# A chunked delta-rule attention stage: 32-row block inverses and a four-step solve against 64-row inverses and a two-step solve

**Trace summary.** How to read it: one execution, slowest core, us unless ns; L and a number is a source line. 1 busy time by engine, 2 the same in 40 slices (tenths; PEclk the granted TensorE clock), 3 DMA queues, 4 the chain that set the end, 5 groups by cost and what they waited for, 6 DMA issues and landing times. The chain is left out here.

```text
span 1890.9 us, 33763 instructions; the slowest of 8 cores (1870.3 to 1890.9 us)
## 1 busy us (share of the span) xinstructions
PE 1573.8 (83%) x13962; PEld 1397.5 (74%) x13962; DVE 1321.4 (70%) x1584; ACT 694.0 (37%) x1429; POOL 928.1 (49%) x677
## 2 busy tenths in 40 slices
PE   0247689998989898989989998989898997687785
PEld 0125679897989897978879897979798986375474
DVE  7757775968696878686685968786969752563553
ACT  1353142442434343322242443434333222463462
POOL 6316061838383948453261938473839233520611
PEclk9856585877787887776685877777778667797897
DMA  1030000000000000100000000000000003100000
GB/s 34 17 108 6 1 4 1 5 3 3 1 7 1 7 19 3 69 6 6 3 4 2 4 3 3 6 3 2 7 1 6 1 4 113 53 1 1 0 1 8
DMA packets 19161, 24.98 MB, mean 13 GB/s; under 512 B 4528, under 2 KB 15322, under 8 KB 18498
## 3 DMA queue, kind: packets, MB, share of 16 engines
q1 hardware_dynamic: 18146, 22.49, 3.7%
q10 hardware_dynamic: 864, 0.33, 0.1%
HBM read 15.67 MB, written 7.14 MB: 12 GB/s over the span
## 5 line engine op out<-in xcount | busy, mean ns | idle before, releaser
L827 PE MATMUL ps_main<-delta_w,delta_invt 32*32 32x64 f32 x4096 | 376.6, 274 | 6.8 <-DVE delta_w L563 4.3
L827 PEld LDWEIGHTS ps_main<-delta_w,delta_invt 32*32 32x32 f32 x4096 | 362.5, 156 | 15.5 <-issue 14.6
L994 ACT ACTIVATE delta_u<-ps_main 32x512 f32<-32x512 f32 x256 | 150.4, 588 | 607.4 <-PE ps_main L827 607.4
L1218 DVE TENSOR_TENSOR delta_w<-delta_w,ps_main 32x512 f32<-32x512 f32 x192 | 130.3, 686 | 296.1 <-PE ps_main L810 295.3
L810 PE MATMUL ps_main<-delta_u,delta_am 32*32 32x64 f32 (+2 forms) x3072 | 322.1, 302 | 0.0
L810 PEld LDWEIGHTS ps_main<-delta_u,delta_am 32*32 32x32 f32 (+2 forms) x3072 | 311.8, 167 | 13.4 <-issue 13.3
L1073 POOL TENSOR_TENSOR delta_rotated<-delta_xqk,cs 128x1024 f32<-128x1024 f32 x104 | 273.4, 2629 | 17.8 <-ACT delta_xqk L950 12.3
L1062 POOL TENSOR_SCALAR delta_rn<-delta_ss 128x2 f32<-128x2 f32 (+1 forms) x64 | 15.8, 246 | 481.0 <-ACT delta_sq L926 478.1
L770 PE MATMUL ps_front<-delta_kr 64*128 64x128 f32 x1024 | 95.5, 345 | 96.6 <-DVE delta_am L1152 90.5
L770 PEld LDWEIGHTS ps_front<-delta_kr 64*128 64x128 f32 x1024 | 84.6, 248 | 103.3 <-DVE delta_am L1152 96.7
L1130 POOL TENSOR_TENSOR delta_qm<-delta_qm,delta_decay 128x1024 f32<-128x1024 f32 x40 | 117.9, 2972 | 87.6 <-ACT delta_qm L967 87.6
(11 more groups left out here) (288 smaller groups left out, 2985.7 us busy)
## 6 DMA issues: line engine op xcount, KB each, us to landing
scratch_cs_s<-setup_turns SPq DMA_DIRECT2D x1, 2048.0 KB, 11.9
cs<-scratch_cs_s SPq DMA_DIRECT2D x1, 2048.0 KB, 7.8
kept_wqkv<-in_wqkv SPq DMA_DIRECT2D x2, 768.0 KB
wh<-in_Wh SPq DMA_DIRECT2D x2, 640.0 KB, 8.1
scratch_rows_s<-setup_rows SPq DMA_DIRECT2D x2, 640.0 KB
delta_rows<-scratch_rows_s SPq DMA_DIRECT2D x16, 80.0 KB
scratch_o_s<-delta_inter SPq DMA_DIRECT2D x10, 128.0 KB, 1.7
scratch_gate_s<-setup_gate SPq DMA_DIRECT2D x2, 512.0 KB, 3.8
```

The lines of the kernel that those rows point to most:

```text
L827: mm = nc.tensor.matmul(pmv[b][rows_k, i, :], invt[rows_k, :, b * M + place(i)], w_[b][rows_k, i, :], start=True, stop=True)
L994: nc.scalar.activation(u_[b][rows_k], pmv[b][rows_k], ACT.Copy).then_inc(u_copied[k], 1)
L1218: nc.vector.tensor_tensor(w_[b][rows_k], w_[b][rows_k], pmv[b][rows_k], ALU.add).then_inc(r_ready[k - 1], 1)
```

**Old kernel.**

| | before |
|---|---|
| time, median of 3 (lowest to highest) | 1893.97 us (1888.82 to 1897.88) |
| profiled execution, its own time | 1892.67 us |
| its span | 1890.9 us |
| TensorE matmul busy | 1573.8 us (83%), 13962 records |
| VectorE busy | 1321.4 us (70%) |
| ScalarE busy | 694.0 us (37%) |
| GpSimd busy | 928.1 us (49%) |
| mean granted TensorE clock, slowest core | 0.762 |
| TensorE busy from 1100 to 1500 us (400 us) | 185.09 + 189.46 us |
| VectorE busy in the same 400 us | 147.32 + 160.62 us |
| idle of TensorE on VectorE's decayed key products (line 1152), 240 to 1500 us | 68.4 us in 14 waits |
| granted clock 1013.7 to 1034.2 us (middle of a solve) | 0.51 |
| granted clock 1035.2 to 1047.3 us (its end and what follows) | 1.00 |

**Task.**

```python
def step(S, inp):
    q_t, k_t, v_t, b_g, b_beta = inp
    S = S * jnp.exp(b_g)[..., None, None]
    kv = jnp.einsum('mbhk,mbhkv->mbhv', k_t, S)
    dv = (v_t[None] - kv) * b_beta[..., None]
    S = S + k_t[..., :, None] * dv[..., None, :]
    o_t = jnp.einsum('mbhk,mbhkv->mbhv', q_t, S)
    return (S, o_t)
_, ys = jax.lax.scan(step, S0, (qt, kt, vt, gt, bt))
mode_w = jax.nn.softmax(mode_logits, axis=-1)
o = jnp.einsum('tmbhv,hm->bthv', ys, mode_w)
gate = jax.nn.sigmoid((x @ Wg).reshape(B, T, H, DV))
return (o * gate).reshape(B, T, H * DV) @ Wo
```

**Patch.**

- The solve. 32x32 inverses are still made on VectorE. Then TensorE joins two of them into a 64-row inverse (`blocks_across`, `join_blocks`: 64 matmuls of 32x32 by 32 columns each, with ScalarE copies between), and the solve has two steps of 64 rows instead of four of 32.
- The outputs. The weights of the modes are put on the values before the solve instead of on the solved rows behind it; queries are scaled by the decay since the start of the chunk (`log_since_start`, `fade_queries`), and the product with the state, the product with the solved rows and the sum over modes go into one accumulation whose result is transposed (`outputs`). The products of queries with the state, their gate product and their sum over modes are gone, and with them the transposes in the mixing stage behind.
- The state holds 64 rows a mode compactly (two modes of a pair in the partition halves), without the zero blocks of before. Keys, not the solved rows, are multiplied by the decay to the end of the chunk (`fading_keys`).
- The decay is written where the decayed key products go, and VectorE takes the query products straight from PSUM; `less_state` is on VectorE in every round that meets a state, with the gate product in PSUM.
- The order of work on every engine is new, and projections run three rounds ahead instead of two.

```diff
+R = 64
+NR = C // R
+GM = 3 * M + PAIRS
...
-def less_state(nc, eng, q, m, w_, v_, gate):
-    ops = nc.vector if m.full else nc.gpsimd
-    eng.wait_ge(q["v_copied"], nth(m.r, L - 1))
-    for b in range(L):
-        eng.wait_ge(q["ks_copied"], nth(m.k, b))
-        ops.tensor_tensor(w_[b][:], w_[b][:], over(gate[:, b, 0:M], DV), ALU.mult).then_inc(q["ks_scaled"], 1)
-        eng.wait_ge(q["ks_scaled"], nth(m.k, b))
...
+        pm4 = ctx.enter_context(nc.psum_tensor("ps_main", [P, L, M * DV], F32))
+        pm = [pm4[:, b] for b in range(L)]
+        pmv = [p.rearrange("p (m v) -> p m v", m=M) for p in pm]
+        pf = [ctx.enter_context(nc.psum_tensor(f"ps_front{k}", [P, W], F32)) for k in range(2)]
         pfm = [p[:].rearrange("p (m c) -> p m c", m=M) for p in pf]
+        across_ps, joined_ps = [pm4[:, 2 * k:2 * k + 2].rearrange("p b (u s) -> p (b u) s", s=Q) for k in range(2)]
+        ks_lane = [pm4[:, b // 2 * 2:b // 2 * 2 + 2, b % 2 * PAIRS * DV:(b % 2 + 1) * PAIRS * DV]
+                   .rearrange("p e (g v) -> p e g v", g=PAIRS) for b in range(L)]
+        o_ps = [pf[j][:, 0:C] for j in range(L // 2)]
...
+        qg = [sb(f"qg{b}", [P, PAIRS, C]) for b in range(L)]
         am4 = [sb(f"am{k}", [P, L, M, C]) for k in range(2)]
         am = [[a[:, b] for b in range(L)] for a in am4]
-        qm = [sb(f"qm{b}", [P, M, C]) for b in range(L)]
-        decay = [sb(f"decay{b}", [P, M, C]) for b in range(L)]
+        qm = [[sb(f"qm{k}_{b}", [P, M, C]) for b in range(L)] for k in range(2)]
...
+        invn = blk_room[:, 0:Q * Q].rearrange("p (s u) -> p s u", u=L * M)
+        across = terms[:].rearrange("p (u s) -> p u s", s=Q)
+        kt = [sb(f"kt{b}", [P, M, DK]) for b in range(L)]
...
+        state = [sb(f"state{b}", [P, PAIRS, DV]) for b in range(L)]
+        faded = [sb(f"faded{b}", [P, PAIRS, DV]) for b in range(L)]
...
+            def log_since_start(n):
+                for b in range(L):
+                    take_room(b % 2, q["gx_ready"], nth(n.f, b))
+                    for i in range(M):
+                        own = slice(i % 2 * DK, (i % 2 + 1) * DK)
+                        mm = nc.tensor.matmul(pfm[b % 2][own, i // 2, :], selb[:, place(i), 0:DK],
+                                              rows_t[n.r % 2][:, b, :], start=True, stop=True)
+                    mm.then_inc(q["gx_ps"], 1)
...
+            def blocks_across(m):
+                pe.wait_ge(q["invt_ready"], m.r + 1)
+                for half in range(2):
+                    for j in range(L * M // 2):
+                        for pair in range(2):
+                            up, low = slice(2 * pair * Q, (2 * pair + 1) * Q), slice((2 * pair + 1) * Q, (2 * pair + 2) * Q)
+                            u = (pair + half) % 2 * (L * M // 2) + j
+                            mm = nc.tensor.matmul(across_ps[low, u, :], am4[m.r % 2][up, u // M, u % M, low],
+                                                  invn[up, :, u], start=True, stop=True)
+                mm.then_inc(q["across_ps"], 1)
+            def join_blocks(m):
+                pe.wait_ge(q["across_copied"], 2 * (m.r + 1))
+                for half in range(2):
+                    for j in range(L * M // 2):
+                        for pair in range(2):
+                            up, low = slice(2 * pair * Q, (2 * pair + 1) * Q), slice((2 * pair + 1) * Q, (2 * pair + 2) * Q)
+                            u = (pair + half) % 2 * (L * M // 2) + j
+                            mm = nc.tensor.matmul(joined_ps[up, u, :], across[low, u, :], invt[low, :, u],
+                                                  start=True, stop=True)
+                mm.then_inc(q["joined_ps"], 1)
...
+            def keys_with_state(n):
+                last = ROUNDS[n.r - 1]
                 for b in range(L):
-                    wait_apart(pe, u_copied[k - 1], nth(m.r, b), apart)
+                    pe.wait_ge(q["s_done"], nth(last.s, b))
+                    if b % 2 == 0:
+                        pe.wait_ge(q["s_done"], nth(last.s, b + 1))
                     for i in range(M):
-                        mm = nc.tensor.matmul(pmv[b][rows_k, i, :], am[m.r % 2][b][0:k * Q, place(i), rows_k],
-                                              u_[b][0:k * Q, i, :], start=True, stop=True)
-                    mm.then_inc(a_ps[k - 1], 1)
+                        own = slice(i % 2 * DK, (i % 2 + 1) * DK)
+                        mm = nc.tensor.matmul(ks_lane[b][:, i % 2, i // 2, :], kr[n.r % 2][b][own, i // 2, :],
+                                              state[b][own, i // 2, :], start=True, stop=True)
+                    mm.then_inc(q["ks_ps"], 1)
...
             def times_inverse(m, k):
-                rows_k = slice(k * Q, (k + 1) * Q)
+                rows_k = slice(k * R, (k + 1) * R)
                 for b in range(L):
                     if k == 0:
-                        if m.full:
-                            wait_apart(pe, q["qs_copied"], nth(m.f, b), apart)
-                        if m.r > 0 and not m.meets:
-                            wait_apart(pe, q["o_ready"], nth(ROUNDS[m.r - 1].f, b), apart)
-                        wait_apart(pe, q["w_ready"], nth(m.r, b), apart)
+                        if b == 0:
+                            wait_apart(pe, q["joined_copied"], 2 * (m.r + 1), apart)
+                            wait_apart(pe, q["placed"], NQ * (m.r + 1), apart)
+                        if m.meets:
+                            wait_apart(pe, q["w_ready"], nth(m.k, b), apart)
+                        else:
+                            wait_apart(pe, q["vm_ready"], nth(m.r, b), apart)
                     else:
-                        wait_apart(pe, r_ready[k - 1], nth(m.r, b), apart)
+                        wait_apart(pe, r_ready, nth(m.r, b), apart)
                     for i in range(M):
-                        mm = nc.tensor.matmul(pmv[b][rows_k, i, :], invt[rows_k, :, b * M + place(i)],
+                        mm = nc.tensor.matmul(pmv[b][rows_k, i, :], am[m.r % 2][b][rows_k, place(i), rows_k],
                                               w_[b][rows_k, i, :], start=True, stop=True)
                     mm.then_inc(t_ps[k], 1)
+            def less_earlier(m):
+                up, low = slice(0, R), slice(R, 2 * R)
+                for b in range(L):
+                    wait_apart(pe, u_copied[0], nth(m.r, b), apart)
+                    for i in range(M):
+                        mm = nc.tensor.matmul(pmv[b][low, i, :], am[m.r % 2][b][up, place(i), low],
+                                              u_[b][up, i, :], start=True, stop=True)
+                    mm.then_inc(a_ps, 1)
+            def outputs(m, j):
+                take_room(j, q["o_ready"], pair_no(m, j))
+                lanes = (2 * j, 2 * j + 1)
+                for b in lanes:
+                    pe.wait_ge(u_copied[1], nth(m.r, b))
+                    pe.wait_ge(q["qg_ready"], nth(m.f, b))
+                for p in range(PAIRS):
+                    for b in lanes:
+                        own = slice(b % 2 * DV, (b % 2 + 1) * DV)
+                        nc.tensor.matmul(o_ps[j][own, :], state[b][:, p, :], qg[b][:, p, :], start=(p == 0), stop=False)
+                for i in range(M):
+                    for b in lanes:
+                        own = slice(b % 2 * DV, (b % 2 + 1) * DV)
+                        mm = nc.tensor.matmul(o_ps[j][own, :], u_[b][:, i, :], qm[m.r % 2][b][:, place(i), :],
+                                              start=False, stop=(i == M - 1))
+                mm.then_inc(q["o_ps"], 1)
+            def next_state(m, b):
+                pe.wait_ge(u_copied[1], nth(m.r, b))
+                if m.meets:
+                    pe.wait_ge(q["s_faded"], nth(m.d, b))
+                    for p in range(PAIRS):
+                        nc.tensor.matmul(pm[b][:, p * DV:(p + 1) * DV], turn[:, b * PAIRS + p, :], faded[b][:, p, :],
+                                         start=True, stop=False, skip_group_check=True)
+                pe.wait_ge(q["kt_ready"], nth(m.s, b))
+                for i in range(M):
+                    own = slice(i % 2 * DK, (i % 2 + 1) * DK)
+                    mm = nc.tensor.matmul(pm[b][own, i // 2 * DV:(i // 2 + 1) * DV], kt[b][:, i, :], u_[b][:, i, :],
+                                          start=not m.meets, stop=True, skip_group_check=True)
+                mm.then_inc(q["ds_ps"], 1)
...
+                blocks_across(m)
                 if n:
-                    log_decays(n)
-                if n:
-                    keys_with_keys(n, range(L))
-                pe.wait_ge(q["invt_ready"], m.r + 1)
-                times_inverse(m, 0)
-                less_earlier(m, 1)
-                times_inverse(m, 1)
-                if n2:
-                    project(n2, (0, 1))
-                less_earlier(m, 2)
-                times_inverse(m, 2)
-                less_earlier(m, 3)
-                if n2:
```

(211 more changed lines are left out.)

467 lines of the change are left out of this document (205 added, 262 removed).

**Effect.** The edit saved 3.2% of the run time.

The new kernel takes 1831.82 us (median of 4, 1830.95 to 1834.18) against 1892.19 us, a ratio of 0.968 with a 95% interval of 0.9653 to 0.9707. It is faster by about 60 us, a good third of what was forecast, and lies above the forecast range.

The account below looks back on a forecast made before the run. TensorE, busy about 94% of the delta stage, was taken as the bound; ten rounds at 15 us and six at 2 us saved, plus a few us in mixing, took 1894 us to about 1730 us, range 1655 to 1815 us.

Parts of the forecast that it names:

- The sum itself: Whole kernel: ten rounds at 15 us and six at 2 us less, 162 us, plus a few in mixing, giving about 1730 us.
- the new order of work costs 2 us a round, for the copies between the joining steps: Delta stage, full rounds: 2 us added for waits on ScalarE's copies between the joining steps.
- the 5 us wait on VectorE goes with the earlier key products: Delta stage, full rounds: TensorE's 5 us wait on VectorE mostly goes because the key products come earlier.
- full rounds fall from 99 to about 82 us: Delta stage: a full round, 99 us from one solve to the next, becomes about 82 us.
- the solve costs 35 us at half clock against 44: Delta-stage solve: 21 us of 64-column records plus 14 us of joining against 44 us, so 9 or 10 us less a round.
- what is saved is half-clock time of the solve, and all other work keeps its price: Delta stage: the solve runs mostly at half clock; its 9 or 10 us saving holds if the clock stays low throughout.
- rounds without outputs (66 us) gain little because VectorE limits them: Delta-stage rounds without outputs: 66 us each, gaining about 2 us, as VectorE with some 62 us of work becomes their limit.
- the compact state saves 2 us a round: Delta stage, full rounds: holding the state compactly saves 2 us.
- the outputs save 3.7 + 3 us a full round and cost 2: Delta stage, full rounds: query-state products (3.7 us) go, outputs shrink by perhaps 3 us, scaled queries cost 2 us.
- a few us in the mixing stage: Mixing stage: a few us saved, on top of the 162 us from the rounds.
- `less_state` (the share of the old state taken off the values) loses its slow form on VectorE: VectorE, full rounds: the slow form of 2.4 us each goes, keeping VectorE at about 67 us, below TensorE.
- The forecast's opposite case (1920 us): Delta stage: a serial cross-engine chain idles TensorE, keeping its clock low; 10 us lost a round, about 1920 us; slower: 0.07.

**Why the prediction was right in direction and wrong in size.**

The forecast was 1730 us (1655 to 1815), and the kernel takes 1831.8 us.

**The main cause of the outcome.** TensorE has less to do in the solve, and what it has counts. In the delta stage the solve with its joining keeps TensorE busy for 392 us where it was 677, which is 285 us less. That such work is on the path was shown by doubling: with the solve's inverse products issued twice (112 us more work at the full-clock reckoning, where the new solve saves 115), the kernel took 1979.3 us, 147.5 more, and so more than the 1892 us of the kernel before. The old solve was not put back into the new order. Two things took most of the gain away. TensorE's idle time in the stage rose from 122 to 227 us, and all the other work of the stage, which should have shrunk, rose from 657 to 771 us of busy time, since 500 us of it run at half clock where 140 did. The stage is 66 us shorter (-285 + 114 + 105).

Two places of the idle time are shown by experiment. With only the projections moved to the unused halves of their buffers and issued ahead, the kernel took 1763.2 us (68.6 less). With only the additions between the two solve steps moved ahead of VectorE's inverse rows, it took 1799.7 us (32.1 less). With both it took 1725.8 us. That this is within 5 us of the forecast is a coincidence: the solve saves almost twice what was forecast (285 against 152 us), and the other work costs more than before where it was to cost less.

**The sum itself.** The terms of a full round (9 to 10 us for the solve, 3.7 for the query-state products, 3 for the outputs, 2 for the state, up to 5 for the wait on VectorE, less 2 for the scaled queries) come to about 21 us, which makes 99 us into 78 and not 82. The 99 us were the longest round; from inverses to inverses, the other full ones took 93 to 97 us.

**Step: the new order of work costs 2 us a round, for the copies between the joining steps.** This step failed. The joining's own copies are hardly waited for (2.2 us between the joining steps and 8.4 us behind them, in all rounds together). What costs is that projection, log decays, projection, log decays alternate through the same two buffers. Each handover waits until the sums of squares, GpSimd's power and the normalised copy are through: 87.3 us in 26 waits. The other is VectorE's program order, 49.8 us in 10 waits. Together these are 137 us, more than the rise of 105, since an older wait went at the same time. The first could be read from the diff: the old kernel had its projections between solve steps, which use other buffers.

**Step: the 5 us wait on VectorE goes with the earlier key products.** Right: TensorE's wait for the decayed key products fell from 90.5 us in the whole kernel to 0.8 us.

**Step: full rounds fall from 99 to about 82 us.** From the last transposition of the inverses in one round to that in the next, the four middle full rounds of the first group took 93.2 to 96.9 us before and 83.8 to 92.1 after. With both changes of order they take 80.8 to 82.0 us. So the order cost 10 to 11 us in three of these four rounds and 2 us in the last. That the rounds then come near 82 us is again a matter of errors that cancel.

**Step: the solve costs 35 us at half clock against 44.** It was mis-sized, and by luck the other way. Joining products were priced at half of a 64-column product, 55 ns at half clock, 14 us a round. They take 30 ns at either clock, 61 + 61 us over 16 rounds, 7.6 us a round. The solve with its joining is 404 us busy in all, 25 us a round where 44 were; it saved nearly 300 us of busy time, counted by lines. A part of that is no saving: at the full-clock reckoning it is 115 to 119 us, and half clock moved from the solve to other work.

**Step: what is saved is half-clock time of the solve, and all other work keeps its price.** This step failed too. The forecast priced the saved products at half clock (110 ns) and put a change of the clock in the rest of the round at nothing. TensorE was busy at half clock for 710 us of the stage before and 730 after: 340 us less in the solve, 360 us more in the rest. The log decays, unchanged in number, ran almost wholly at full clock before (153.8 us) and run at half now (225.9 us), and keys with queries went from 41.2 to 69.0 us. The share of busy time at half clock rose from 53% to 63%. That idle time ahead of the work alone explains it was tested and is not so: with the wait ahead of the log decays mostly gone (21.7 us) they still took 230.7 us; with fillers in that wait they took 193.8 us and the kernel 14.8 us less. What the rest of it hangs on stays open.

**Step: rounds without outputs (66 us) gain little because VectorE limits them.** They took 72 to 79 us before, not 66. In the first group they went from 76.4, 79.3 and 72.0 us to 65.1, 82.7 and 90.2. VectorE is busy 56 to 60 us of each, where 62 were forecast, so it isn't their limit. That the preparation of full rounds three ahead makes the last two of them longer was not tested. In full rounds VectorE is busy about 60 us where 67 were forecast.

**Step: the compact state saves 2 us a round.** Only in part. The products with solved rows fell from 52 to 35 us at the full-clock reckoning. The faded state has 64 columns a product instead of 128, but its 384 records cost 138 ns at full clock where 119 had been, with weights of 128 x 128 as before. The product of keys and state costs 52 us of work as before. Together that is some 11 us in 14 rounds.

**Step: the outputs save 3.7 + 3 us a full round and cost 2.** Right: over ten full rounds they went from 136 to 89 us of busy time, 4.7 us a round.

**Step: a few us in the mixing stage.** They did not come: behind the delta stage the kernel took 305.8 us before and 305.3 after, and the time ahead of it rose from 128.7 to 133.5 us.

**Step: `less_state` (the share of the old state taken off the values) loses its slow form on VectorE.** Right: 2.38 + 1.81 us a lane became 0.69 + 0.69 us.

**Unforeseen at the start:** the last transposition of the first inverses begins at 217.6 us instead of 201.6. That three rounds are projected ahead is the likely reason, and it was not tested.

The forecast's opposite case (1920 us) was a chain of state, key products, lower inverse blocks, transposes and joining copies that leaves TensorE idle and its clock low. Longer idle time and a lower clock came, but by other paths: the copies of the joining are waited for 10.6 us in all and the inverses 45.6 us in 3 waits, 19.2 us of it at the start of the stage.

**What to carry to other kernels.**

When a change rewrites the order on every engine, put idle time and the granted clock of all other work beside the difference of busy times; here busy time fell by 171 us in the stage and the stage by 66. Walk through each buffer that two kinds of work share, and ask whose reader stands between two writers on the busiest engine. Half of a buffer that one kind of work leaves free can be given to another; together with issuing that work earlier this was worth 69 us here. An engine that is idle for a third of the time can still hold up the busiest one, if a short operation that is waited for stands behind a long one that isn't. And when a variant's total comes out near the forecast, check each term before you believe the sum.

**What the runs showed of the hardware.**

- Small products have a price that the clock does not change. A block of 128 records with 32x32 weights and 32 columns of float32, alternating between tiles of the array, took 3.80 us at full clock (the one that starts at 383.9 us of the new kernel) and 3.82 us at half (the one at 219.6 us), 30 ns a record; with 64 columns and 64x64 weights it was 62 and 110 ns. The Trainium skill states such a floor ("TensorE: Matmul & The Clock Gate", section "Wait — 56ns, not 53.3ns?"): starts are never closer than about 25 ns, however few the columns. The average spacing here, 28 ns, lies just above it, but single starts in the trace do not keep to it: they come 5 to 12 and about 45 to 52 ns apart in turns.
- A fully busy TensorE can stay at half clock for long: in the kernel before, 1013.7 to 1034.2 us, 20.50 us busy of 20.50, had a granted clock of 0.51 in the 32-row solve steps. In the new kernel with the projections ahead, 592.5 to 611.6 us was busy throughout (19.10 of 19.10) at 0.50. The Trainium skill says in the section "What's actually happening" of "TensorE: Matmul & The Clock Gate" that the clock is low by default and that activity releases it; here being busy was not enough in these stretches.
- Only 0.5 and 1.0 were granted in the profiled executions of the two kernels, but a third level came up elsewhere. The new kernel with the projections ahead has it on its slowest core behind the delta stage, in stretches of 71.50 and 74.20 us:

```profile
core 2: us, PE busy (x) PEld busy (x) DVE busy (x) ACT busy (x) POOL busy (x), PEclk, DMA share, GB/s
1522.90:1594.40 71.50, 63.06 (x385) 56.85 (x384) 39.12 (x73) 40.13 (x90) 12.96 (x10) 0.81 0.00 1
1662.80:1737.00 74.20, 64.24 (x389) 57.60 (x387) 39.34 (x75) 39.72 (x90) 12.95 (x10) 0.81 0.00 1
```

  What brings it on is not shown. That one execution took 1771.3 us, the other three 1761.2 to 1763.9 us.
- Work without use can pay: 156 recorded filler products (49.2 us) made the kernel 14.8 us faster.
- VectorE's product of 512 float32 columns by a broadcast gate, with data and gate in SBUF, hangs on whether GpSimd works at the same time. In the last round of the kernel before it took 0.65 us with GpSimd idle and 1.53 us with GpSimd busy all through:

```profile
1525.42 0.65 DVE L561 TENSOR_TENSOR delta_w<-delta_w,delta_gates 128x512 f32<-128x512 f32 x1
1526.11 0.69 DVE L563 TENSOR_TENSOR delta_w<-delta_w,delta_v 128x512 f32<-128x512 f32 x1
1526.27 5.77 POOL L1111 TENSOR_TENSOR delta_qs<-delta_qs,delta_gates 128x512 f32<-128x512 f32 x4 [1.69 <-ACT delta_qs L1016]
1526.71 1.53 DVE L561 TENSOR_TENSOR delta_w<-delta_w,delta_gates 128x512 f32<-128x512 f32 x1
```

  Of its 40 records, two met an idle GpSimd (0.65 and 0.68 us); the other 38 took 1.53 to 2.90 us. With the data in PSUM, as in the new kernel, all 56 took 0.69 or 0.70 us, whether GpSimd worked or not. So what changed is that the product no longer slows down beside GpSimd.
